# First self-attention of a four-layer perceiver: the order of VectorE's and TensorE's work at the end, and a doubling that moves to ScalarE

## The chip, the cores and the metric

The kernel runs on one core of a Trainium2 chip. The time is that of one launch in device microseconds (us); a measurement is the median of several launches. The engines are TensorE (PE in the profile, its weight loads PEld), VectorE (DVE), ScalarE (ACT), GpSimd (POOL) and SyncE (SP). Each runs its own queue of instructions in order, and they wait for each other through semaphores.

## The reference

The whole program is four layers of cross-attention, self-attention and feed-forward on x, 16 batches of 64 rows of 128 numbers. The change touches the first self-attention alone, which weighs by inverse squared distance. Cut to what matters, with q, k, v split into 16 heads of 8 numbers:

```python
qkv = x @ w_qkv + b_qkv                      # x: the layernorm of the running x
q, k, v = jnp.split(qkv, 3, axis=-1)
...
dot = jnp.einsum('bhid,bhjd->bhij', q, k)
q_norm_sq = jnp.sum(q * q, axis=-1, keepdims=True)
k_norm_sq = jnp.sum(k * k, axis=-1, keepdims=True)
vals = q_norm_sq + k_norm_sq.transpose(0, 1, 3, 2)
scores = dot * dot / (vals - 2.0 * dot + EPSILON) * SCORE_SCALE
mask = jnp.triu(jnp.ones((Lq, Lq), dtype=scores.dtype), k=1) * -1000000000.0
scores = scores + mask[None, None, :, :]
attn = jax.nn.softmax(scores, axis=-1)
out = jnp.einsum('bhij,bhjd->bhid', attn, v)
...
return out @ w_out + b_out                   # added to the running x
```

The kernel squares the dots, multiplies by the reciprocal of the distance `vals - 2.0 * dot + EPSILON`, adds the mask, subtracts the largest of a row and takes the exponential.

## The kernel before

The 16 batches are worked on in 8 pairs t = 0 to 7 (NT is 8; a pair fills the 128 partitions). In the stage's head TensorE makes keys and queries for two halves n of the pairs, in PSUM; VectorE adds the key's bias (L1583, `kT`); ScalarE adds the query's bias (L1511, `qT`) and squares the query (L1512, `qsq`); VectorE doubles and negates the query (L1588, `qm2`, which the profile prints as qm) and adds the small constant to the squares (L1590).

For each pair TensorE makes the dots (L1429, `dots`) and, in three parts, the squared distance (L1447, `far`): the squares of the queries, the doubled queries with the keys `Kb`, and ones with the squared keys `Ksq` (made by ScalarE in `key_squares`, L1527). ScalarE squares the dots (L1533). VectorE takes the reciprocal `R` of the distance (L1596, `invert`). GpSimd multiplies both and adds the mask (`mix`); for the last pair VectorE does this itself (L1609 and L1611 in `mix_and_shift`). VectorE finds the largest of each row (L1603, `find_max`), ScalarE takes exponentials (L1549, `exps`; for the last pair after a subtraction on VectorE, L1614, and as two operations, L1545). TensorE turns them in two halves of four turns (L1459, `turn`), ScalarE copies each half (L1556, `weights`), and TensorE sums with the values (L1466, `sums`). VectorE normalises the sums (L1621 and L1625, `normalise`), TensorE turns them (L1472, `turn_sums`), VectorE copies (L1631, `turned_sums`), TensorE multiplies by the output weights (L1476, `output`), and VectorE adds to x (L1637, `add`).

The order on each engine is written out by hand, in a loop over steps i whose body works on several pairs at once. In step i VectorE does invert(i), find_max(i-1), normalise(i-2), turned_sums(i-3) and add(i-4); in step 7 `mix_and_shift(7)` stands between the largest and normalise. TensorE's step i waits for add(i-5) (`y_added`), then does turn_sums(i-3), output(i-4), and in turns the dots and distances of pair i+1 with the two halves of turn(i-2), and last sums(i-2).

Stages are separated by barriers. Each stage takes its semaphores from a pool of 72 (`c.sem`); after a stage GpSimd clears each semaphore that it used (L89) and credits it with one (L81), while the other engines are already in the layernorm of the next stage. This stage uses 46: 9 in the layernorm, 3 for the bias row, 34 in `attention_distance_scores`.

Of the kernel before, what the change touches and what calls it, by code (L numbers as in the profile page):

```python
# [5 lines left out]
ALU = mybir.AluOpType  # L6
ACT = mybir.ActivationFunctionType
# [1293 lines left out]
def attention_distance_scores(c, Wqkv, bias, Wo):  # L1301
# [6 lines left out]
    with ExitStack() as st:  # L1308
# [25 lines left out]
        q_made, k_made, v_made = c.sem("q_made"), c.sem("k_made"), c.sem("v_made")  # L1334
        rows_ready, neg_ready = c.sem("rows_ready"), c.sem("neg_ready")
        q_ready, qsq_raw, q_forms = c.sem("q_ready"), c.sem("qsq_raw"), c.sem("q_forms")
        k_ready, v_ready, v_filled = c.sem("k_ready"), c.sem("v_ready"), c.sem("v_filled")
        pool_order, mask_ready, biased = c.sem("pool_order"), c.sem("mask_ready"), c.sem("x_biased")
        kb_ready, ksq_ready, dots_ready, far_ready = (c.sem(n) for n in ("kb_ready", "ksq_ready", "dots_ready", "far_ready"))
# [12 lines left out]
        def query_bank(n):  # L1352
            return psM[:] if n else psF[:, 0, 0, :]

        with nc.Block() as block:
# [44 lines left out]
            @block.tensor  # L1400
            def _(pe):
                def project(n):
                    cols = slice(n * HALF, n * HALF + HALF)
                    pe.matmul(key_bank(n), Wk, c.xnT[:, cols], start=True, stop=True).then_inc(k_made, 1)
                    pe.matmul(query_bank(n), Wq, c.xnT[:, cols], start=True, stop=True).then_inc(q_made, 1)

                def values(p):
                    out = psM if p % 2 == 0 else psT[:].rearrange("p a t -> p (a t)")
                    if p == 0:
                        pe.wait_ge(qsq_raw, 2 + ONE)  # L1410
                    elif p == 1:
                        pe.wait_ge(k_ready, 2 + ONE)
                    else:
                        pe.wait_ge(v_ready, 2 * (p - 1) + ONE)
                    for n in range(4):
                        own = c.xnT[:, (4 * p + n) * S:(4 * p + n) * S + S]
                        for e in range(2):
                            last = pe.matmul(out[rows(e), n * 128:n * 128 + 128], own, Wv, start=True, stop=True)
                    last.then_inc(v_made, 1)

                def dots(t):
                    pe.wait_ge(kb_ready, 2 * t + 2 + ONE)
                    pe.wait_ge(q_ready, t // 4 + 1 + ONE)
                    if t:
                        pe.wait_ge(squared, t + ONE)
                    for b in range(2):
                        own = slice(t * 128 + b * S, t * 128 + b * S + S)
                        for g in range(2):
                            last = pe.matmul(psD[rows(b), g, :], qT[rows(g), own], Kb[rows(g), t % 2, b], start=True,  # L1429
                                             stop=True)  # L1430
                    last.then_inc(dots_ready, 1)

                def far(t, part):
                    if part == 0:
                        pe.wait_ge(q_forms, 2 * (t // 4) + 2 + ONE)
                        if t == 0:
                            pe.wait_ge(rows_ready, 1 + ONE)
                        if t >= 2:
                            pe.wait_ge(inverted, t - 1 + ONE)
                    if part == 2:  # L1440
                        pe.wait_ge(ksq_ready, t + 1 + ONE)
                    for b in range(2):
                        own = slice(t * 128 + b * S, t * 128 + b * S + S)
                        for g in range(2):
                            q, k = [(qsq[rows(g), own], group_rows[rows(g)]), (qm2[rows(g), own], Kb[rows(g), t % 2, b]),
                                    (c.ones[rows(g), 0:S], Ksq[rows(g), t % 2, b])][part]
                            last = pe.matmul(psF[rows(b), t % 2, g, :], q, k, start=(part == 0), stop=(part == 2))  # L1447
                    if part == 2:
                        last.then_inc(far_ready, 1)

                def turn(t, half):
                    pe.wait_ge(e_ready, 2 * t + half + 1 + ONE)
                    if t == 0 and half == 0:
                        pe.wait_ge(v_ready, 8 + ONE)
                    elif t or half:
                        pe.wait_ge(pt_ready, 2 * t + half + ONE)
                    for a in range(4):
                        h = 8 * half + 2 * a
                        last = pe.transpose(psT[:, a, :], P[:, t % 3, h:h + 2, :].rearrange("p h k -> p (h k)"), c.ident[:])  # L1459
                    last.then_inc(turned, 1)  # L1460

                def sums(t):
                    pe.wait_ge(pt_ready, 2 * t + 2 + ONE)
                    for a in range(8):
                        for b in range(2):
                            last = pe.matmul(psO[rows(b), 2 * a:2 * a + 2, :], PT[:, t % 2, a, rows(b)],  # L1466
                                             V[:, 2 * t + b, a, :, :], start=True, stop=True)
                    last.then_inc(o_ready, 1)

                def turn_sums(t):  # L1470
                    pe.wait_ge(o_normed, t + 1 + ONE)
                    pe.transpose(psOT, O[:, t % 2].rearrange("p h v -> p (h v)"), c.ident[:]).then_inc(o_turned, 1)  # L1472

                def output(t):
                    pe.wait_ge(ot_ready, t + 1 + ONE)
                    pe.matmul(psY, OT[:, t % 2, :], Wo, start=True, stop=True).then_inc(y_ready, 1)  # L1476

                for n in range(2):
                    project(n)
                dots(0)  # L1480
                for part in range(3):
                    far(0, part)
                for p in range(4):
                    values(p)
                for i in range(NT + 4):
                    if i == 2:
                        pe.wait_ge(v_ready, 8 + ONE)
                    if i == 4:
                        pe.wait_ge(ot_ready, 1 + ONE)
                    elif i >= 5:  # L1490
                        pe.wait_ge(y_added, i - 4 + ONE)
                    if 0 <= i - 3 < NT:
                        turn_sums(i - 3)
                    if 0 <= i - 4 < NT:
                        output(i - 4)
                    for part in range(3):
                        if part == 0 and i + 1 < NT:
                            dots(i + 1)
                        if i + 1 < NT:
                            far(i + 1, part)  # L1500
                        if part < 2 and 0 <= i - 2 < NT:
                            turn(i - 2, part)
                    if 0 <= i - 2 < NT:
                        sums(i - 2)

            @block.scalar
            def _(act):
                def query(n):
                    cols = slice(n * HALF, n * HALF + HALF)
                    act.wait_ge(q_made, n + 1 + ONE)  # L1510
                    act.activation(qT[:, cols], query_bank(n), ACT.Identity, bias=bias[:, 0:1]).then_inc(q_ready, 1)  # L1511
                    act.activation(qsq[:, cols], query_bank(n), ACT.Square, bias=bias[:, 0:1]).then_inc(qsq_raw, 1)  # L1512

                def values(p):
                    src = psM[:] if p % 2 == 0 else psT[:].rearrange("p a t -> p (a t)")
# [63 lines left out]
            def _(dve):  # L1579
# [4 lines left out]

                def query_forms(n):
                    cols = slice(n * HALF, n * HALF + HALF)
                    dve.wait_ge(q_ready, n + 1 + ONE)
                    dve.tensor_scalar(qm2[:, cols], qT[:, cols], -2.0, None, ALU.mult).then_inc(q_forms, 1)  # L1588
                    dve.wait_ge(qsq_raw, n + 1 + ONE)
                    dve.tensor_scalar(qsq[:, cols], qsq[:, cols], EPS / 8, None, ALU.add).then_inc(q_forms, 1)  # L1590

# [10 lines left out]
                        dve.wait_ge(neg_ready, t - 1 + ONE)  # L1602
                    dve.reduce_max(mx[:, t % 2, :], P[:, t % 3], axis=X).then_inc(max_found, 1)  # L1603

                def mix_and_shift(t):
                    p, m = P[:, t % 3], mx[:, t % 2, :]
                    dve.wait_ge(squared, t + 1 + ONE)
                    dve.wait_ge(inverted, t + 1 + ONE)
                    dve.tensor_tensor(p, p, R[:, t % 2], ALU.mult).then_inc(mixed, 1)  # L1609
                    dve.wait_ge(mixed, t + 1 + ONE)  # L1610
                    dve.tensor_tensor(p, p, bc(mask[:], [128, H, S]), ALU.add).then_inc(masked, 1)  # L1611
                    find_max(t)
                    dve.wait_ge(max_found, t + 1 + ONE)
                    dve.tensor_tensor(p, p, bc(m.rearrange("p (h a) -> p h a", a=1), [128, H, S]), ALU.subtract  # L1614
                                      ).then_inc(shifted, 1)
# [26 lines left out]
                for i in range(NT + 4):  # L1642
                    if i < NT:
                        invert(i)
                    if 0 <= i - 1 < NT - 1:
                        find_max(i - 1)
                    if i == NT - 1:
                        mix_and_shift(i)
                    if 0 <= i - 2 < NT:
                        normalise(i - 2)  # L1650
                    if 0 <= i - 3 < NT:
                        turned_sums(i - 3)
                    if 0 <= i - 4 < NT:
                        add(i - 4)
                dve.wait_ge(y_added, NT + ONE)


# [2076 lines left out]
```

## Time and profile before

| | us |
|---|---|
| median of 3 runs | 4374.75 |
| lowest and highest of them | 4373.93, 4376.27 |
| profiled execution | 4374.6 |
| its span | 4372.8 |
| this stage in it, behind the bias row | 454.9 to 556.0 |

In the rows below, times count from the span's start. A row of a timeline stands for one instruction or several like it: start, length, engine, line of the kernel, what it writes and reads, how many, and in brackets how long the engine was idle before and who ended that.

### The profile page before, as it was taken

Reading aid. Unit: us, or ns where it says so; the run is one execution under the profiler, and the core shown is the slowest. Engines: PE = TensorE matmul, PEld = TensorE weight load, DVE = VectorE, ACT = ScalarE, POOL = GpSimd, SP = SyncE. Lnnn points to the kernel's source line nnn. Section 1 sums busy time; section 2 is a strip of 40 time slices with the busy share of each in tenths; the row PEclk is TensorE's granted clock in tenths of the full one; section 3 lists DMA queues with packets and bytes.
Section 4 is the critical chain, followed back from the end, with each engine's and each line's share of the span. In section 5 each row is a group of like instructions: output and inputs, shape, how many; then the busy total and the mean of one; then the engine's idle time right before and its main releaser. Section 6 shows DMA issues by size and latency. Waiting matters only on the chain. (4 is left out here: it accounts for less than half of the span.)

```text
span 4372.8 us, 71369 instructions
## 1 busy us (share of the span) xinstructions
PE 3492.3 (80%) x25855; PEld 2823.6 (65%) x25855; DVE 3406.9 (78%) x5454; ACT 2810.9 (64%) x4654; POOL 1036.8 (24%) x1058
## 2 busy tenths in 40 slices
PE   6445739999999688999999985777777777777787
PEld 3334327999999566899999852555555555555576
DVE  5675767877877633877777656999999999999844
ACT  3112516666666444666666533999999999999832
POOL 0000503111210201221121011444444444444310
PEclk9555869999999898999999987999999999999988
DMA  8743011111110111111111001000000000000000
GB/s 279 102 66 100 4 40 39 39 31 39 39 31 16 24 42 58 32 38 31 32 38 31 18 11 41 16 16 16 31 16 16 16 16 31 16 16 9 1 23 18
DMA packets 186345, 161.32 MB, mean 37 GB/s; under 512 B 7996, under 2 KB 174092, under 8 KB 185996
## 3 DMA queue, kind: packets, MB, share of 16 engines
q1 hardware_dynamic: 182604, 142.83, 12.4%
q10 hardware_dynamic: 3392, 13.93, 0.9%
q8 instruction: 207, 3.39, 0.3%
q14 instruction: 142, 1.16, 0.1%
HBM read 127.36 MB, written 20.20 MB: 34 GB/s over the span
## 5 line engine op out<-in xcount | busy, mean ns | idle before, releaser
L538 PEld LDWEIGHTS psU<-ctxN,ST 128*128 128x128 f32 x6656 | 852.5, 191 | 98.1 <-issue 39.2
L538 PE MATMUL psU<-ctxN,ST 128*128 128x129 f32 x6656 | 866.7, 275 | 20.5 <-issue 20.5
L1170 DVE MAX8 top<-pairs 128x8 f32<-128x801 f32 (+1 forms) x512 | 709.1, 1406 | 4.5
L624 ACT ACTIVATE ST<-ST 128x512 f32<-128x512 f32 (+1 forms) x832 | 513.3, 625 | 165.3 <-DVE ST L726 161.5
L1135 POOL TENSOR_TENSOR P<-P,EX 128x1601 f32<-128x1601 f32 x128 | 459.7, 3591 | 544.0 <-ACT P L1045 544.0
L939 PE MATMUL psU<-ctxN,PT 128*128 128x129 f32 (+1 forms) x3328 | 432.1, 282 | 167.7 <-ACT PT L1053 167.5
L726 DVE TENSOR_TENSOR ST<-ST,psB 128x512 f32<-128x512 f32 (+1 forms) x832 | 556.3, 677 | 2.8 <-PE psB L557 2.7
L712 DVE TENSOR_TENSOR psA<-psA,ST 128x512 f32<-128x512 f32 x640 | 446.6, 698 | 136.8 <-ACT ST L616 69.5
L939 PEld LDWEIGHTS psU<-ctxN,PT 128*128 128x128 f32 (+1 forms) x3328 | 397.1, 194 | 190.0 <-ACT PT L1053 189.7
L1175 DVE MATCH_REPLACE8 pairs<-top,pairs 128x801 f32<-128x801 f32 (+1 forms) x384 | 482.3, 1256 | 0.0
L917 PE MATMUL psS<-KT,stat 128*128 128x512 f32 (+1 forms) x1024 | 389.4, 523 | 16.6 <-DVE pairs L1154 15.8
L526 PE MATMUL psS<-statL,ctxH 128*128 128x512 f32 x832 | 392.2, 471 | 6.3 <-ACT ST L616 2.9
L616 ACT ACTIVATE ST<-psS,key_bias 128x512 f32<-128x512 f32 (+1 forms) x416 | 283.9, 682 | 145.0 <-PE psS L526 140.0
L619 ACT ACTIVATE ST<-psS 128x512 f32<-128x512 f32 (+1 forms) x416 | 246.5, 592 | 166.5 <-PE psS L526 161.0
L526 PE MATMUL psS<-statH,ctxH 128*128 128x512 f32 x832 | 330.5, 397 | 0.0
L526 PE MATMUL psS<-statH,ctxL 128*128 128x512 f32 x832 | 327.3, 393 | 0.0
L917 PEld LDWEIGHTS psS<-KT,stat 128*128 128x128 f32 x1024 | 190.0, 196 | 211.8 <-issue 210.8
L927 PE MATMUL psT<-ident,P 128*128 128x128 f32 (+1 forms) x1664 | 253.2, 281 | 89.9 <-ACT KT L997 72.3
L927 PEld LDWEIGHTS psT<-ident,P 128*128 128x128 f32 (+1 forms) x1664 | 193.0, 143 | 152.6 <-ACT KT L997 86.5
L656 POOL CAST ctxH<-ctxM 128x1601 fp32r<-128x1601 f32 x30 | 45.6, 1520 | 1011.4 <-DVE ctxM L685 1011.4
L1053 ACT ACTIVATE PT<-psT 128x512 f32<-128x512 f32 (+1 forms) x512 | 240.0, 509 | 18.8 <-PE psT L927 18.7
L1029 ACT ACTIVATE sides<-SS,top 128x1601 f32<-128x1601 f32 x128 | 208.1, 1626 | 33.9 <-DVE top L1170 33.8
(508 smaller groups left out, 6224.7 us busy)
## 6 DMA issues: line engine op xcount, KB each, us to landing
ctxT<-ctxT_scratch SPq DMA_DIRECT2D x48, 800.5 KB, 5.0
ctxN<-in_ctx SPq DMA_DIRECT2D x48, 768.0 KB
ctxT_scratch<-trn ACTq DMA_DIRECT2D x16, 800.5 KB
nat<-in_ctx SPq DMA_DIRECT2D x16, 768.0 KB
dist_scratch<-dd SPq DMA_DIRECT2D x8, 800.5 KB
skewed<-in_ctx SPq DMA_DIRECT2D x8, 768.0 KB
ctx_late<-in_ctx SPq DMA_DIRECT2D x8, 768.0 KB
room<-skewed SPq DMA_DIRECT2D x28, 201.0 KB, 4.2
```

The costliest lines, as they stand in the source:

```text
L526: last = pe.matmul(psS[:, i % RING, :], x[:, u // 2 % 2, o:o + 128], q[:, p % 2, heads, queries], start=(n_pass == 0), stop=(n_pass == 2))
L538: last = pe.matmul(psU[:, q, 0:D + 1], ST[0:n, i % SLOTS, q * 128:q * 128 + 128], ctxN[0:n, j, k, 0:D + 1], start=(k == 0 and q % 2 == 0), ...
L616: act.activation(ST[0:n, i % SLOTS, :], psS[0:n, i % RING, :], ACT.Identity, bias=key_bias[0:n, col:col + 1]).then_inc(copied, 1)
L624: act.activation(ST[0:n, i % SLOTS, :], ST[0:n, i % SLOTS, :], ACT.Exp).then_inc(exp_done, 1)
L712: dve.tensor_tensor(psA[:], psA[:], cell, ALU.max).then_inc(folded, 1)
L726: dve.tensor_tensor(cell, cell, psB[0:n, :], ALU.subtract).then_inc(shifted, 1)
L917: last = pe.matmul(psS[:, o:o + w], stat[:, b % 2, 2 * n:2 * n + 2, :], KT[:, b % 2, o:o + w], start=True, stop=True)
L927: last = pe.transpose(psT[0:w, j, (k % 4) * 128:(k % 4) * 128 + 128], P[:, t % 2, o:o + w], c.ident[:])
L939: last = pe.matmul(psU[:, 0:D + 1], PT[0:w, t % 2, k, :], ctxN[0:w, t // TB % 2, k, 0:D + 1], start=(k == 0), stop=(k == NC - 1))
L1135: pool.tensor_tensor(P[:, j, :], P[:, j, :], EX[:, j, :], ALU.mult).then_inc(p_ready, 1)
L1170: dve.max(top[:, j, 8 * n:8 * n + 8], pairs[:, j, 0:width]).then_inc(listed, 1)
L1175: dve.match_replace(pairs[:, j, 0:width], top[:, j, 8 * n:8 * n + 8], pairs[:, j, 0:width], LOW).then_inc(listed, 1)
```

## The change

Three edits. On ScalarE, `query(n)` now doubles and negates the query itself, from SBUF, after its two operations on the bank; VectorE's `query_forms` keeps only the addition to the squares. The second part of `far` waits for a new semaphore, `q_doubled`, and the first part for half as many steps of `q_forms` as before. On VectorE, step 7 normalises pair 5 first, then mixes the last pair, does turned_sums(4) and add(3), and only then finds the last pair's largest and subtracts it. On TensorE, in steps 8 and 9 the first half of turn(i-2) stands ahead of the wait for the add, of turn_sums and of output.

```diff
-                        pe.wait_ge(q_forms, 2 * (t // 4) + 2 + ONE)
+                        pe.wait_ge(q_forms, t // 4 + 1 + ONE)
...
+                    if part == 1:
+                        pe.wait_ge(q_doubled, t // 4 + 1 + ONE)
...
                 for i in range(NT + 4):
                     if i == 2:
                         pe.wait_ge(v_ready, 8 + ONE)
+                    if i - 2 < NT <= i:
+                        turn(i - 2, 0)
...
                     for part in range(3):
+                        if part == 0 and i >= NT:
+                            continue
...
                     act.activation(qsq[:, cols], query_bank(n), ACT.Square, bias=bias[:, 0:1]).then_inc(qsq_raw, 1)
+                    act.wait_ge(q_ready, n + 1 + ONE)
+                    act.activation(qm2[:, cols], qT[:, cols], ACT.Copy, scale=-2.0).then_inc(q_doubled, 1)
...
                 def query_forms(n):
                     cols = slice(n * HALF, n * HALF + HALF)
-                    dve.wait_ge(q_ready, n + 1 + ONE)
-                    dve.tensor_scalar(qm2[:, cols], qT[:, cols], -2.0, None, ALU.mult).then_inc(q_forms, 1)
                     dve.wait_ge(qsq_raw, n + 1 + ONE)
...
-                    if i == NT - 1:
-                        mix_and_shift(i)
                     if 0 <= i - 2 < NT:
                         normalise(i - 2)
+                    if i == NT - 1:
+                        mix(i)
                     if 0 <= i - 3 < NT:
                         turned_sums(i - 3)
                     if 0 <= i - 4 < NT:
                         add(i - 4)
+                    if i == NT - 1:
+                        find_max(i)
+                        shift(i)
```

VectorE's rows in its step 7, before, from the last reciprocal on (R is the reciprocal of the distance, P the scores, mx the largest, li and O the normalised sums, OT their turned copy):

```order
L1596 RECIPROCAL R<-psF 128x1024
L1603 TENSOR_REDUCE mx<-P 128x16
L1609 TENSOR_TENSOR P<-P,R 128x1024
L1611 TENSOR_TENSOR P<-P,mask 128x1024
L1603 TENSOR_REDUCE mx<-P 128x16
L1614 TENSOR_TENSOR P<-P,mx 128x1024
L1621 RECIPROCAL li<-psM 128x16
L1625 TENSOR_TENSOR O<-psM,li 128x128
L1631 COPY OT<-psM 128x128
L1637 TENSOR_TENSOR x<-x,psM 128x128
```

The same place in the changed kernel, whose line numbers are higher by 5 to 9:

```order
L1603 RECIPROCAL R<-psF 128x1024
L1610 TENSOR_REDUCE mx<-P 128x16
L1630 RECIPROCAL li<-psM 128x16
L1634 TENSOR_TENSOR O<-psM,li 128x128
L1616 TENSOR_TENSOR P<-P,R 128x1024
L1618 TENSOR_TENSOR P<-P,mask 128x1024
L1640 COPY OT<-psM 128x128
L1646 TENSOR_TENSOR x<-x,psM 128x128
L1610 TENSOR_REDUCE mx<-P 128x16
L1623 TENSOR_TENSOR P<-P,mx 128x1024
```

The normalisation of pair 5 moved ahead of all four operations on the last pair's scores, the copy and the add to x ahead of two of them.

TensorE's rows of steps 8 and 9, before, behind the sums of pair 5 (psM<-ident,O is turn_sums, psM<-Wo,OT output, psT<-ident,P a turn, psM<-V,PT the sums):

```order
L1466 MATMUL psM<-V,PT 64x18 x16
L1472 MATMUL psM<-ident,O 128x128
L1476 MATMUL psM<-Wo,OT 128x128
L1459 MATMUL psT<-ident,P 128x128 x8
L1466 MATMUL psM<-V,PT 64x18 x16
L1472 MATMUL psM<-ident,O 128x128
L1476 MATMUL psM<-Wo,OT 128x128
L1459 MATMUL psT<-ident,P 128x128 x8
L1466 MATMUL psM<-V,PT 64x18 x16
```

And in the changed kernel:

```order
L1469 MATMUL psM<-V,PT 64x18 x16
L1462 MATMUL psT<-ident,P 128x128 x4
L1475 MATMUL psM<-ident,O 128x128
L1479 MATMUL psM<-Wo,OT 128x128
L1462 MATMUL psT<-ident,P 128x128 x4
L1469 MATMUL psM<-V,PT 64x18 x16
L1462 MATMUL psT<-ident,P 128x128 x4
L1475 MATMUL psM<-ident,O 128x128
L1479 MATMUL psM<-Wo,OT 128x128
L1462 MATMUL psT<-ident,P 128x128 x4
L1469 MATMUL psM<-V,PT 64x18 x16
```

The first four of each eight turns moved ahead of the turned sums and the output.

ScalarE's rows of the head in the changed kernel (before, the two rows that write qm_62, the doubled queries, are not there):

```order
L1518 ACTIVATE qT<-psF,bias 128x512
L1519 ACTIVATE qsq<-psF,bias 128x512
L1521 ACTIVATE qm_62<-qT 128x512
L1518 ACTIVATE qT<-psM,bias 128x512
L1519 ACTIVATE qsq<-psM,bias 128x512
L1521 ACTIVATE qm_62<-qT 128x512
L1536 ACTIVATE Ksq<-Kb 128x1024
L1542 ACTIVATE P<-psD 128x1024
```

The second doubling stands ahead of the first key squares, Ksq.

## Rows read from the trace of the kernel before

**Rows 1.** Stretches: the stage's head, middle and end, and one in a late stage.

```profile
core 0: us, PE busy (x) PEld busy (x) DVE busy (x) ACT busy (x) POOL busy (x), PEclk, DMA share, GB/s
454.50:465.65 11.15, 10.32 (x42) 3.70 (x44) 6.92 (x6) 4.71 (x7) 8.94 (x13) 0.73 0.00 0
465.65:538.70 73.05, 51.91 (x541) 25.48 (x539) 68.92 (x40) 52.95 (x154) 47.08 (x27) 0.86 0.01 1
538.70:556.00 17.30, 11.19 (x91) 8.82 (x91) 2.65 (x11) 3.42 (x6) 0.00 (x0) 0.50 0.00 0
...
2897.60:2901.00 3.40, 3.40 (x7) 1.47 (x6) 3.37 (x4) 2.77 (x6) 3.40 (x2) 0.50 0.00 0
```

**Rows 2.** Timeline of VectorE in the head.

```profile
459.41 2.76 DVE L1588 TENSOR_SCALAR qm<-qT 128x512 f32<-128x512 f32 x1 [1.67 <-ACT qT L1511]
...
465.65 6.56 DVE L1596 RECIPROCAL R<-psF 128x1024 f32<-128x1024 f32 x1
```

**Rows 3.** Timeline of TensorE in the head.

```profile
462.78 1.09 PE L1447 MATMUL psF<-group_rows,qsq 64*64 64x512 f32 x8 [0.43 <-DVE qsq L1590]
...
464.54 1.04 PE L1447 MATMUL psF<-Ksq,ones 64*64 64x512 f32 x8
```

**Rows 4.** Timeline of TensorE at the end.

```profile
522.62 1.11 PE L1466 MATMUL psM<-V,PT 128*64 128x18 f32 x32
...
531.11 1.90 PE L1466 MATMUL psM<-V,PT 128*64 128x18 f32 x32 [0.69 <-ACT PT L1556]
538.75 0.47 PE L1472 MATMUL psM<-ident,O 128*128 128x128 f32 x1 [5.75 <-DVE x L1637]
...
539.45 1.06 PE L1459 MATMUL psT<-ident,P 128*128 128x128 f32 x4
541.29 1.09 PE L1459 MATMUL psT<-ident,P 128*128 128x128 f32 x4 [0.78 <-ACT PT L1556]
...
546.74 1.06 PE L1459 MATMUL psT<-ident,P 128*128 128x128 f32 x4
...
550.35 1.90 PE L1466 MATMUL psM<-V,PT 128*64 128x18 f32 x32 [0.69 <-ACT PT L1556]
```

**Rows 5.** Timeline of VectorE at the end.

```profile
531.75 1.16 DVE L1603 TENSOR_REDUCE mx<-P 128x16 f32<-128x1024 f32 x1
532.83 1.21 DVE L1609 TENSOR_TENSOR P<-P,R 128x1024 f32<-128x1024 f32 x1
...
536.59 1.23 DVE L1614 TENSOR_TENSOR P<-P,mx 128x1024 f32<-128x1024 f32 x1
...
545.01 0.26 DVE L1621 RECIPROCAL li<-psM 128x16 f32<-128x16 f32 x1 [6.31 <-PE psM L1466]
```

**Rows 6.** Timeline of ScalarE at the end.

```profile
533.20 3.93 ACT L1549 ACTIVATE P<-P,nmx 128x64 f32<-128x64 f32 x16
540.55 0.60 ACT L1556 ACTIVATE PT<-psT 128x512 f32<-128x512 f32 x1 [3.42 <-PE psT L1459]
...
542.91 1.14 ACT L1545 ACTIVATE P<-P 128x512 f32<-128x512 f32 x2
```

**Rows 7.** Instructions of line 1545: shortest, median, longest in ns.

```profile
L1545 ACT ACTIVATE P<-P x2: 618/620/621, 542.9 to 543.4; 128x512 f32<-128x512 f32 x2
```

**Rows 8.** Timeline of ScalarE in the head.

```profile
461.37 0.69 ACT L1511 ACTIVATE qT<-psM,bias 128x512 f32<-128x512 f32 x1 [1.41 <-PE psM L1405]
...
462.52 1.06 ACT L1527 ACTIVATE Ksq<-Kb 128x1024 f32<-128x1024 f32 x1
```

**Rows 9.** Timeline of GpSimd in the head.

```profile
459.88 2.02 POOL L1387 MEMSET V<- 128x2304 f32 x1
```

**Rows 10.** Timeline of VectorE in the next stage.

```profile
556.51 0.87 DVE L175 BATCH_NORM_STATS2 ln_stats<-x 128x6 f32<-128x128 f32 x4 [0.51 <-PEq L1355]
...
564.46 1.32 DVE L2984 TENSOR_REDUCE s<-w 128x70 f32<-128x1120 f32 x1 [3.31 <-PEq L153]
```

**Rows 11.** Timeline of GpSimd in the next stage.

```profile
563.60 0.34 POOL L168 MEMSET w<- 32x128 f32 x2 [35.26 <-issue]
```

**Rows 12.** The page's first line.

```profile
span 4372.8 us, 71369 instructions
```

More of the change, by code:

```diff
@@ L1336, in attention_distance_scores @@
         q_ready, qsq_raw, q_forms = c.sem("q_ready"), c.sem("qsq_raw"), c.sem("q_forms")
+        q_doubled = c.sem("q_doubled")
         k_ready, v_ready, v_filled = c.sem("k_ready"), c.sem("v_ready"), c.sem("v_filled")
@@ L1603, in find_max, with mix @@
                     dve.reduce_max(mx[:, t % 2, :], P[:, t % 3], axis=X).then_inc(max_found, 1)
-                def mix_and_shift(t):
-                    p, m = P[:, t % 3], mx[:, t % 2, :]
+                def mix(t):
+                    p = P[:, t % 3]
                     dve.wait_ge(squared, t + 1 + ONE)
@@ L1611, in mix_and_shift, with shift @@
                     dve.tensor_tensor(p, p, bc(mask[:], [128, H, S]), ALU.add).then_inc(masked, 1)
-                    find_max(t)
+                def shift(t):
+                    p, m = P[:, t % 3], mx[:, t % 2, :]
                     dve.wait_ge(max_found, t + 1 + ONE)
```

## The prediction

> **What bounds the kernel now.** The stages run one after another with a barrier between them, so a microsecond that leaves this stage leaves the whole time. I read the stage in three stretches from the table of stretches [rows 1]. In its head (11.15 us) TensorE is busy for 10.32 us. In its middle (73.05 us) VectorE is busy for 68.92 us, mostly with reciprocals of 6.55 us each: VectorE is the bound there. In its end (17.30 us) no engine is: TensorE 11.19, ScalarE 3.42, VectorE 2.65 us. That is a chain, where each engine waits for the next, and the clock granted to TensorE is 0.50, its lower level of 1.2 GHz.
>
> Then I read the timelines of the engines at the two ends. In the head the first reciprocal starts at 465.65 [rows 2], right behind the third group of far matmuls, which started at 464.54. The first group had started at 462.78, after 0.43 us of idle TensorE that the row puts down to VectorE's biased squares [rows 3]. VectorE was late with these because its doubling of the queries, 459.41 with 2.76 us, stood ahead of them [rows 2].
>
> At the end the row to see is TensorE's 538.75: 5.75 us idle, ended by VectorE's add to x [rows 4]. That add stands in VectorE's queue behind four operations on the last pair's scores, 532.83 to 537.82 [rows 5], while the sums it has to do with were complete at 533.01 (531.11 and 1.90 [rows 4]). Behind it TensorE runs the turned sums, the output, and only then the turns (539.45). So ScalarE, whose exponentials of pair 6 began at 533.20 and took 3.93 us, copies the first turned half at 540.55 after 3.42 us idle [rows 6]. From there to the end everything is serial.
>
> **The head.** ScalarE gets two operations, 128x512 from SBUF to SBUF. The nearest row is the exponential of that shape, 0.62 us [rows 7]; queued behind another it costs ScalarE about 0.57. The first doubling falls into the 1.41 us that ScalarE idled before the second query copy at 461.37 [rows 8], and costs nothing. The second stands ahead of the key squares of pair 0, which started at 462.52 and took 1.06 [rows 8]: they start at about 463.09 and end at 464.15.
>
> VectorE's biased squares can start at 459.96, when ScalarE's raw squares end (461.37 less the 1.41 idle). Even if they take as long as the doubling that stood there, 2.76 us, they end at 462.72, as before. The doubling ended at 462.17, 0.27 us after GpSimd's fill of V (459.88 and 2.02, [rows 2, 9]); I take the same end for the squares. Then the first far group follows the dots with nothing between, at 462.35, and the third could start 1.76 us later at 464.11 (464.54 less 462.78). It has to wait for the key squares until about 464.18. The head gives 464.54 - 464.18 = **0.36 us**. TensorE's and ScalarE's value steps follow on without a gap, and the middle starts earlier as a whole.
>
> From both sides: at most 0.43, the idle time that is taken away; at worst ScalarE's doubling takes 2.76 us like VectorE's. Then the first ends at 462.7, the query copy is 1.3 late, and the key squares start 4 us late, which makes the third group some 3.2 us late: a loss of 3 us. I take 0.62, the row of the same engine, shape and memories.
>
> The 2.76 us came beside GpSimd work, and ended with it. The Trainium skill, SBUF — State Buffer, section Who interferes with whom, says that a VectorE operation of this kind and GpSimd lock one pair of ports against each other for a whole instruction, while ScalarE waits for nobody. By that rule the head's sum stays at the gain; by the row of VectorE it would be the loss of 3 us.
>
> **The end, first lead.** VectorE's largest of pair 6 ends at 532.91 (531.75 and 1.16 [rows 5]), and the sums of pair 5 are there at 533.01, so normalise(5) starts at 533.05 with a wait of about 0.15. Its reciprocal, 0.26 in the row at 545.01 [rows 5], and a product like it take 0.50. The two operations of mix(7) then start at 533.55 instead of 532.83, and take 1.25 each (three starts from 532.83 to 536.59 [rows 5]), the second a little less since nothing waits for it. The copy OT and the add to x follow, half of the four short operations that lie between 537.82 and 538.7. So add(3) ends at about 536.45 instead of 538.7. The last pair's largest and subtraction come after it: the subtraction ends at about 538.85, where it ended at 537.82.
>
> Who waits for that? Only ScalarE's exponentials of pair 7, and these stand behind the copies of pair 6. TensorE now takes the first half's turns of pair 6 ahead of its wait on the add: half of the exponentials is done at about 533.20 + 3.93 / 2 = 535.2, and four turns take 1.06 [rows 4], until 536.4. ScalarE copies that half right after its exponentials, at about 537.1, where it did at 540.55: **3.45 us** earlier. Turned sums and output (0.70 us, 538.75 to 539.45) fit between 536.5 and the second half's turns at 537.85 (537.1 + 0.60 + the 0.14 that lies between 541.15 and 541.29 [rows 4, 6]). Second copy, sums(6) and normalise(6) follow as before. The exponentials of pair 7, 542.91 before, come at about 539.4, and the subtraction is done 0.5 us ahead of them.
>
> **The end, second lead.** Before, sums(6) end at 545.0 (the releaser of VectorE's 545.01 [rows 5]), and the turns of pair 7 start at 546.74 [rows 4]: between them lie VectorE's four short operations and two matmuls. Now these turns follow sums(6) at once, and the short operations run beside the turns and the copy (1.06 + 0.60 + 0.18 us). That gives 546.74 - 545.0 = **1.74 us**. From the sums at 550.35 [rows 4] on nothing changes.
>
> Bounds of the end: at least the first lead without the second, 3.45; at most both plus the faster clock of the second rival.
>
> **What the new semaphore costs.** q_doubled is one more semaphore for GpSimd to clear and credit after the stage. The next stage's first VectorE work is at 556.51, but GpSimd reaches its first fill at 563.60, 7.09 us later, and VectorE goes on past the barrier only at 564.46 [rows 10, 11]. Between lie 46 semaphores (counted in the code of this stage), so one costs 7.09 / 46 = 0.15 us, and it lies on the path: **-0.15 us**.
>
> **Sum.** 0.36 + 3.45 + 1.74 - 0.15 = 5.40 us. The profiled execution took 4374.6 us (its span is 4372.8 [rows 12]), so 4369.2; the median of the three runs, 4374.75, stands 0.15 higher than the profiled execution. 0.2%, about what a measurement of this kernel can tell from no change, is 8.7 us.
>
> **Rivals.**
> - *Only the first lead pays.* If the last pair's subtraction comes late, ScalarE holds the exponentials of pair 7 and the second lead waits for them. By the rows it has 0.5 us before they are held and about 1.3 more before the turns are. 4374.6 - 0.36 - 3.45 + 0.15 = 4370.9.
> - *TensorE's clock rises at the end*, since its work now lies closer. The sums took 1.11 us at 522.62, when the granted clock was at the higher level, and 1.90 at 531.11 [rows 4]. Two sums would give 1.6 and four turns of 1.06, halved less some fixed part, 1.8: 4365.8. Against it: TensorE was busy for 11.19 of 17.30 us there and was granted 0.50 throughout [rows 1]. The Trainium skill, TensorE: Matmul & The Clock Gate, Part 4, says that transposes do not count as busy in the same way; by that rule the turns that are moved do not raise the clock, and the trace agrees so far (0.50).
> - *The change does not do it*: normalise(5) waits for late sums with mix(7) queued behind it, and all the end moves with it. The sums come 0.1 us after VectorE is free; they would have to come 5 us later. 4374.6.
> - *Slower*: all later stages start 5.4 us earlier against the changes of TensorE's clock, and meet more half-speed stretches. One such stretch in a late stage lasted 3.40 us with TensorE busy throughout [rows 1]; it costs at most half of that, 1.7 us, where TensorE is the bound. From four more stretches the kernel is slower (5.4 / 1.7 = 3.2), from nine by 0.2%: 4374.6 - 5.4 + 6.8 = 4376. Against it: three runs lie within 2.34 us.
>
> **How the numbers follow.** The forecast, both leads, 0.72; one lead alone 0.12; the faster clock 0.08; no effect 0.05; slower 0.03. The time is the forecast's, 4369.2. The range takes in a single lead and a head that loses 3 us less its own 0.36 (4372.6), and nearly the faster clock: 4365.4 to 4373. Faster by over 0.2% (below 4365.9) has 0.08, slower by over 0.2% 0.02, the rest, 0.90, is within.
>
> **What would show it.** The 5.75 us before TensorE's turned sums of pair 5 shrink to well under 1, with four turns ahead of them; ScalarE's 3.42 us before the copy of pair 6 disappear; normalise(7) comes some 5.3 us earlier, the first reciprocal 0.36; both doublings on ScalarE take 0.62. It is wrong if ScalarE's doublings are long, if the exponentials of pair 7 wait for VectorE, or if the stage is 5 us shorter and the whole time is not.

## The result and the profile after

| | before | after |
|---|---|---|
| median, us (20 runs each, one chip) | 4375.66 | 4367.24 |
| lowest and highest, us | 4370.64, 4382.03 | 4362.25, 4373.33 |
| profiled execution, us | 4374.6 | 4362.8 |
| its span, us | 4372.8 | 4361.1 |

The ratio is 0.998, with a 95% interval of 0.9974 to 0.9987. The median fell by 8.4 us, 0.19%: just inside the 0.2% and in the range, 2 us below the forecast. The interval stands for 5.7 to 11.4 us, so the sum of 5.40 lies just under it. The profiled pair differs by 11.8 us, more than twice the sum.

The stage itself did what the sum says. Its length, from the first BATCH_NORM_STATS2 of its layernorm to that of the next stage, went from 109.87 to 104.30 us. It started 1.23 us earlier in this execution, so 1.23 is taken off every difference of positions below. First the stretches of the changed kernel: head, middle, and as end the last 17.30 us up to the last add to x, as in [rows 1].

```profile
core 0: us, PE busy (x) PEld busy (x) DVE busy (x) ACT busy (x) POOL busy (x), PEclk, DMA share, GB/s
453.20:464.14 10.94, 10.43 (x42) 3.57 (x44) 3.92 (x5) 5.70 (x9) 8.67 (x13) 0.72 0.00 0
464.14:531.90 67.76, 51.72 (x541) 25.37 (x539) 63.56 (x34) 49.25 (x139) 47.00 (x27) 0.89 0.01 1
531.90:549.20 17.30, 11.48 (x91) 8.77 (x91) 8.02 (x18) 7.05 (x22) 0.00 (x0) 0.50 0.00 0
```

The middle is 5.29 us shorter (73.05 - 67.76). In the end VectorE is busy for 8.02 instead of 2.65 us and ScalarE for 7.05 instead of 3.42: work that stood ahead of the chain now runs beside it. The clock is 0.50, as before.

The head, on VectorE, on ScalarE and on GpSimd:

```profile
458.76 2.18 DVE L1597 TENSOR_SCALAR qsq<-qsq 128x512 f32<-128x512 f32 x1 [2.25 <-ACT qsq L1519]
...
461.52 0.41 DVE L1597 TENSOR_SCALAR qsq<-qsq 128x512 f32<-128x512 f32 x1
464.14 6.56 DVE L1603 RECIPROCAL R<-psF 128x1024 f32<-128x1024 f32 x1 [2.21 <-PE psF L1450]
```

```profile
458.62 0.63 ACT L1521 ACTIVATE qm<-qT 128x512 f32<-128x512 f32 x1
...
461.35 0.63 ACT L1521 ACTIVATE qm<-qT 128x512 f32<-128x512 f32 x1
461.88 1.05 ACT L1536 ACTIVATE Ksq<-Kb 128x1024 f32<-128x1024 f32 x1
```

```profile
458.64 2.02 POOL L1388 MEMSET V<- 128x2304 f32 x1
```

ScalarE's doublings are short. VectorE's first squares took over the place and the fate of its doubling: they ended at 460.94. Against [rows 2], 465.65 less 464.14 less 1.23 makes the first reciprocal 0.28 us earlier. In the kernel before, VectorE's own second squares were a second limit on it:

```profile
464.32 1.26 DVE L1590 TENSOR_SCALAR qsq<-qsq 128x512 f32<-128x512 f32 x1
```

They ended at 465.58, when the third far group did too (464.54 and 1.04 [rows 3]). Earlier far matmuls alone would not have started the reciprocal earlier. With the doublings gone from VectorE's queue this second limit is gone too, and the reciprocal now waits for TensorE alone (2.21 us idle).

The end, on TensorE:

```profile
529.63 1.90 PE L1469 MATMUL psM<-V,PT 128*64 128x18 f32 x32 [0.69 <-ACT PT L1565]
533.79 1.11 PE L1462 MATMUL psT<-ident,P 128*128 128x128 f32 x4 [2.27 <-ACT P L1558]
535.00 0.47 PE L1475 MATMUL psM<-ident,O 128*128 128x128 f32 x1
...
536.27 1.09 PE L1462 MATMUL psT<-ident,P 128*128 128x128 f32 x4 [0.37 <-ACT PT L1565]
538.04 1.90 PE L1469 MATMUL psM<-V,PT 128*64 128x18 f32 x32 [0.69 <-ACT PT L1565]
539.87 1.12 PE L1462 MATMUL psT<-ident,P 128*128 128x128 f32 x4
...
543.54 1.90 PE L1469 MATMUL psM<-V,PT 128*64 128x18 f32 x32 [0.69 <-ACT PT L1565]
```

Of the 5.75 us of [rows 4] ahead of the turned sums of pair 5 nothing is left: 535.00 has no idle time. The turns that lead wait 2.27 us for ScalarE's exponentials, and the turns of pair 7 follow the sums of pair 6 at once (539.87). On VectorE and ScalarE:

```profile
536.11 1.22 DVE L1623 TENSOR_TENSOR P<-P,mx 128x1024 f32<-128x1024 f32 x1
539.99 0.26 DVE L1630 RECIPROCAL li<-psM 128x16 f32<-128x16 f32 x1 [2.66 <-PE psM L1469]
...
545.49 0.26 DVE L1630 RECIPROCAL li<-psM 128x16 f32<-128x16 f32 x1 [4.52 <-PE psM L1469]
...
549.71 0.87 DVE L175 BATCH_NORM_STATS2 ln_stats<-x 128x6 f32<-128x128 f32 x4 [0.51 <-PEq L1356]
...
557.80 1.32 DVE L2996 TENSOR_REDUCE s<-w 128x70 f32<-128x1120 f32 x1 [3.46 <-PEq L153]
```

```profile
535.55 0.57 ACT L1565 ACTIVATE PT<-psT 128x512 f32<-128x512 f32 x1
537.89 1.14 ACT L1554 ACTIVATE P<-P 128x512 f32<-128x512 f32 x2
```

Normalise(6) went from 545.01 [rows 5] to 539.99: 5.02 less 1.23 less the head's 0.28 leaves 3.51. ScalarE's 3.42 us of idle time [rows 6] are gone (535.55). The last pair's subtraction ended at 537.33, 0.56 ahead of its exponentials. Normalise(7) is at 545.49, where before it was at 552.29, which adds 1.78:

```profile
552.29 0.26 DVE L1621 RECIPROCAL li<-psM 128x16 f32<-128x16 f32 x1 [6.31 <-PE psM L1466]
```

At the start of the next stage VectorE goes on past the barrier 557.80 - 549.71 = 8.09 us behind its first work, where it was 7.95 [rows 10].

So 5.57 us in the stage less some 0.15 behind it: 5.42, and the sum said 5.40. The question for the experiments is the rest of the measured gain.

### The profile page after: what moved, and what is told of

Same layout as the page of the kernel before. It is cut to its first block and busy times, and to the rows that moved or that the text cites. A ratio compares the mean times of both kernels' runs of the same rounds, so it can differ in the third digit from the quotient of the medians.

```text
span 4361.1 us, 71371 instructions
## 1 busy us (share of the span) xinstructions
PE 3496.2 (80%) x25855; PEld 2823.1 (65%) x25855; DVE 3401.8 (78%) x5452; ACT 2811.4 (64%) x4656; POOL 1038.1 (24%) x1058
```

## The experiments

The expectations name theories by letters. A: each term of the sum stands as worked out. B: what the whole gains beyond it comes from later stages, because they start earlier against the changes of TensorE's clock. C: only the stage's own terms are the change's, and the rest is scatter. The times beside a run are medians, ratios are against runs of the kernel before that were taken beside it, and "mean" is the difference of the means with its standard error. Stage lengths are from each run's profiled execution: this stage, the feed-forward stage behind it, and the cross-attention behind that.

| run | this stage | feed-forward | cross-attention | span |
|---|---|---|---|---|
| before | 109.87 | 82.96 | 824.31 | 4372.8 |
| after | 104.30 | 81.72 | 821.50 | 4361.1 |
| e1_head | 109.46 | 83.11 | 821.49 | 4367.2 |
| e2_normalise | 107.59 | 81.63 | 825.11 | 4369.3 |
| e3_turns | 106.06 | 82.99 | 824.46 | 4369.4 |
| e4_late_end | 109.56 | 82.27 | 822.15 | 4368.8 |
| e5_copy | 110.18 | 83.63 | 824.72 | 4375.0 |
| e6_ten_semaphores | 111.98 | 83.36 | 824.82 | 4379.1 |
| e7_shared | 104.30 | 81.69 | 821.55 | 4365.4 |
| e8_tail | 103.47 | 81.95 | 821.84 | 4369.2 |
| e9_copy_again | 111.92 | 83.13 | 821.56 | 4372.5 |
| e10_after_again | 104.20 | 81.65 | 824.28 | 4367.5 |

**e1_head: the doubling alone.** The kernel before with the edits of the head.

```diff
+        q_doubled = c.sem("q_doubled")
...
-                        pe.wait_ge(q_forms, 2 * (t // 4) + 2 + ONE)
+                        pe.wait_ge(q_forms, t // 4 + 1 + ONE)
...
+                    if part == 1:
+                        pe.wait_ge(q_doubled, t // 4 + 1 + ONE)
...
+                    act.wait_ge(q_ready, n + 1 + ONE)
+                    act.activation(qm2[:, cols], qT[:, cols], ACT.Copy, scale=-2.0).then_inc(q_doubled, 1)
...
-                    dve.wait_ge(q_ready, n + 1 + ONE)
-                    dve.tensor_scalar(qm2[:, cols], qT[:, cols], -2.0, None, ALU.mult).then_inc(q_forms, 1)
```

> Only the doubling moves to ScalarE; VectorE's and TensorE's order at the end is that of before. Measured is the stage's length, from the first VectorE work of its layernorm to that of the next stage's (109.87 us before, 104.30 after). Theory A, each edit pays where the prediction put it: 109.6 (0.28 less, as the first reciprocal came 0.28 earlier after), and 0.15 more in the next stage for the one semaphore, so the whole time is 0.1 less than before, no difference that can be told. Rival, the doubling is what gives most of the 5.6: 104 to 106. Rival on the 3 us by which the whole time fell more than the stage did: if moving code and semaphores alone does it, the whole time is some 3 us less here too.

The stage is 0.41 us shorter, the barrier 0.15 later (8.10 against 7.95). The time is 4372.85 against 4377.91, ratio 0.9992 (0.9983 to 1.0001), mean -3.76 ± 1.22. The stage agrees with A, and the doubling is not where most of the gain comes from. The time fell by some 3 us more than the stage did, as the last rival expected. e5 shows what such a difference is worth.

**e2_normalise: VectorE's order alone.**

```diff
+                    if 0 <= i - 2 < NT:
+                        normalise(i - 2)
                     if i == NT - 1:
-                        mix_and_shift(i)
-                    if 0 <= i - 2 < NT:
-                        normalise(i - 2)
+                        mix(i)
...
+                    if i == NT - 1:
+                        find_max(i)
+                        shift(i)
```

> Only VectorE's order in step 7 is the new one; TensorE keeps the turned sums and the output ahead of the turns. Theory A: the add to x that TensorE waits for ends 2.25 us earlier, the turns of pair 6 come 2.25 earlier, and the second lead is not there: stage 107.6. Rival, the leads of TensorE give everything and VectorE's order is not needed: 109.9. Rival, VectorE's order gives all of the first lead: 106.4.

The stage is 107.59, 2.28 shorter: the add comes earlier, but the turns still stand behind it. TensorE's row of the turned sums of pair 5 shows what is left of the 5.75 us:

```profile
538.04 0.48 PE L1472 MATMUL psM<-ident,O 128*128 128x128 f32 x1 [3.47 <-DVE x L1639]
```

5.75 - 3.47 = 2.28, the whole gain. The time is 4372.6, ratio 0.9994 (0.9985 to 1.0002), mean -4.21 ± 1.05.

**e3_turns: TensorE's order alone.**

```diff
+                    if i - 2 < NT <= i:
+                        turn(i - 2, 0)
...
+                        if part == 0 and i >= NT:
+                            continue
```

> Only TensorE's turns lead in steps 8 and 9; VectorE still works on the last pair's scores ahead of normalise(5). Theory A: the first half of pair 6 is turned and copied 3.5 us earlier, but the second half stands behind the turned sums and the output, which wait for the add to x as before, so the second half's turns start behind them at 539.45 in before's time instead of 541.29: 1.84 less; and the second lead is 1.75: stage 106.3, so the two parts do not add up (2.25 and 3.6 are more than 5.3). Rival, the lead alone gives all: 104.6.

The stage is 106.06, 3.81 shorter. TensorE's rows:

```profile
535.81 1.12 PE L1459 MATMUL psT<-ident,P 128*128 128x128 f32 x4 [2.27 <-ACT P L1553]
...
539.29 0.48 PE L1472 MATMUL psM<-ident,O 128*128 128x128 f32 x1 [2.36 <-DVE x L1641]
```

The turns lead, but the second half still stands behind the late add, with 2.36 us idle. The two orders alone gain 2.28 and 3.81; together they gain 5.29 (3.51 and 1.78), not 6.09. Each removes part of the same wait. From normalise(6) to normalise(7) are 5.50 us here (549.18 - 543.68), as in the changed kernel (545.49 - 539.99), and 7.28 before: TensorE's order alone has the whole second lead, 1.78, and 2.03 of the first. The time is 4371.41, ratio 0.9992 (0.9983 to 1.0), mean -4.48 ± 1.04.

**e4_late_end: the changed kernel with the stage as long as before.** It adds a reciprocal at the end of the stage whose result nothing uses.

```diff
+                dve.reciprocal(R[:, 0].rearrange("p h k -> p (h k)")[:, 0:844],
+                               R[:, 0].rearrange("p h k -> p (h k)")[:, 0:844]).then_inc(y_added, 1)
+                dve.wait_ge(y_added, NT + 1 + ONE)
```

> The changed kernel with one reciprocal of 844 columns on VectorE at the stage's end, which computes nothing that is used and holds the end by about 5.4 us. Everything behind the stage then stands where it stood in the kernel before against the stage's start. The whole time fell by 8.4 us where the stage and its semaphore gave 5.4. Theory B, the other 3 us come from later stages meeting TensorE's clock at other places since they start 5.4 us earlier: this kernel is as slow as before, within 1.5 us. Rival, they come from the changed program itself (its code lies elsewhere): this kernel is 3 us faster than before. Rival, they are scatter of the runs: as before within 1.5 us too, and the kernels with one part alone lie off their stage's gain by as much, to both sides.

The stage is 109.56, and the feed-forward stage, 82.27, lies between those of before and after. The time is 4373.04, ratio 0.999 (0.9982 to 0.9999), mean -3.98 ± 1.26. B expected it to be as slow as before within 1.5 us and missed. But the next run shows that a comparison itself moves by 2.4 ± 1.3 us, so this doesn't refute B on its own. The feed-forward stage's last matmuls, to which the last two runs come back, took 2.94 us here, behind a stage of nearly the old length, where before they took 5.33:

```profile
634.39 2.94 PE L3082 MATMUL pg<-wT,hT 128*128 128x128 f32 x24 [0.68 <-ACT hT L3108]
```

**e5_copy: the kernel before, unedited, as a run of its own.**

> The kernel before, unchanged, run as if it were another. It shows what no change at all looks like: theory B (the 3 us behind the stage, and the 4 us of the kernels that only moved the doubling or kept the stage's length, are clock and load times of later stages, which differ from run to run) lets it differ from before by up to 2 us in the median, with later stages in its profile up to 3 us longer or shorter than in the profile of before. Rival, later stages are the same from run to run and only a changed program moves them: every stage within 0.5 us of before.

The time is 4376.53 against 4377.18, ratio 0.9992 (0.9983 to 1.0001), mean -2.4 ± 1.31. Its stages differ from those of before by up to 0.97 us (a late one, 1523.80 against 1522.83; this one by 0.31). Nothing was changed, so this is what a comparison and a single profile leave uncertain. The means of -3.8, -4.2, -4.5 and -4.0 of e1 to e4 can't be read to better than some 2 us.

**e6_ten_semaphores: the price of a semaphore.** The kernel before with ten that nobody uses.

```diff
+        spare = [c.sem(f"spare_{n}") for n in range(10)]
```

> The kernel before with ten semaphores more in the stage's list, which nobody uses. GpSimd clears and credits 56 instead of 46. Theory A: it reaches its first fill in the next stage 1.5 us later, counted from that stage's first VectorE work (7.09 us before), and VectorE passes the barrier 1.5 us later (7.95 before), so the next stage is 1.5 longer as far as TensorE's clock lets one see. Rival, the clearing is hidden and the barrier waits for something else: 7.95 as before. The whole time then is 1.5 more, or the same.

GpSimd's first fill and VectorE's first work past the barrier, in the next stage:

```profile
568.25 0.34 POOL L168 MEMSET w<- 32x128 f32 x2 [37.52 <-issue]
```

```profile
559.67 0.87 DVE L175 BATCH_NORM_STATS2 ln_stats<-x 128x6 f32<-128x128 f32 x4 [0.51 <-PEq L1356]
...
569.11 1.32 DVE L2985 TENSOR_REDUCE s<-w 128x70 f32<-128x1120 f32 x1 [4.80 <-PEq L153]
```

Behind that stage's start the fill now comes at 568.25 - 559.67 = 8.58 us and VectorE's work at 569.11 - 559.67 = 9.44, where they were 7.09 and 7.95 [rows 10, 11]: +1.49 for ten, 0.149 for one, all of it on VectorE's path. The time is 4379.55, ratio 1.0006 (0.9997 to 1.0015), mean +2.39 ± 0.97. The term of the sum stands. The feed-forward stage is only 0.40 longer than before in this profile (83.36 against 82.96), because its last matmuls took 2.94 us instead of 5.33, with the order of before in the stage ahead of it:

```profile
638.85 2.94 PE L3068 MATMUL pg<-wT,hT 128*128 128x128 f32 x24 [0.68 <-ACT hT L3094]
```

**e7_shared: the changed kernel without the new semaphore.** The doublings are counted on `q_ready`.

```diff
-        q_doubled = c.sem("q_doubled")
...
-                    pe.wait_ge(q_ready, t // 4 + 1 + ONE)
+                    pe.wait_ge(q_ready, 2 * (t // 4) + 1 + ONE)
...
-                        pe.wait_ge(q_doubled, t // 4 + 1 + ONE)
+                        pe.wait_ge(q_ready, 2 * (t // 4) + 2 + ONE)
...
-                    act.wait_ge(q_ready, n + 1 + ONE)
+                    act.wait_ge(q_ready, 2 * n + 1 + ONE)
-                    act.activation(qm2[:, cols], qT[:, cols], ACT.Copy, scale=-2.0).then_inc(q_doubled, 1)
+                    act.activation(qm2[:, cols], qT[:, cols], ACT.Copy, scale=-2.0).then_inc(q_ready, 1)
```

> The changed kernel, with the doubling counted on q_ready (copy and doubling each add one, the waits ask for twice as much), so that the new semaphore is gone. Stage as after, 104.3; the next stage's barrier 0.15 earlier, 7.95 behind its first VectorE work as before instead of 8.09 after. If the time that fell behind the stage came with the new semaphore, this kernel is some 3 us slower than after; by theory A and B it is as after, within 1.5 us.

The stage is 104.30 as after, and the barrier is back at 7.96. The time is 4369.53, ratio 0.9982 (0.9973 to 0.999), mean -7.92 ± 1.11: not told apart from the changed kernel, as 0.15 us can't be. The extra gain isn't tied to the semaphore.

**e8_tail: e7 with a third lead.** In the tail VectorE does turned_sums(6), add(5) and add(6) ahead of normalise(7), and TensorE output(6) ahead of sums(7).

```diff
+                    if i == NT + 1:
+                        pe.wait_ge(y_added, i - 3 + ONE)
+                        output(i - 3)
+                        pe.wait_ge(y_added, i - 2 + ONE)
...
-                    if 0 <= i - 2 < NT:
+                    if 0 <= i - 2 < NT and i != NT + 1:
...
+                    if i == NT + 1:
+                        add(i - 3)
+                        normalise(i - 2)
```

> e7_shared, and the last pairs' small work taken off the chain: in step 9 VectorE copies the turned sums of pair 6 and adds pairs 5 and 6 to x ahead of normalise(7), in the 4.5 us in which it waits for the sums of pair 7, and TensorE makes the output of pair 6 ahead of these sums. The sums of pair 7 then start about 0.35 later, since the add of pair 6 reads the same bank, and behind them only normalise, turn, copy, output and add of pair 7 are left: 1.1 less. Stage 103.5 against 104.3. Rival, the chain behind the sums keeps its length, since each step waits for the next engine anyway: 104.6.

VectorE's rows at the end:

```profile
549.42 0.26 DVE L1633 RECIPROCAL li<-psM 128x16 f32<-128x16 f32 x1 [2.00 <-PE psM L1468]
...
550.63 0.29 DVE L1643 COPY OT<-psM 128x128 f32<-128x128 f32 x1 [0.63 <-PE psM L1474]
...
551.87 0.29 DVE L1649 TENSOR_TENSOR x<-x,psM 128x128 f32<-128x128 f32 x1 [0.95 <-PE psM L1478]
552.67 0.87 DVE L175 BATCH_NORM_STATS2 ln_stats<-x 128x6 f32<-128x128 f32 x4 [0.51 <-PEq L1355]
```

From normalise(7) to the next stage are 3.25 us (552.67 - 549.42) instead of 4.22 (549.71 - 545.49), and the stage is 103.47. The time is 4367.11, ratio 0.9977 (0.9968 to 0.9986), the lowest of all, though its total isn't told apart from e7 or the changed kernel. Only the stage shows the 0.83 us: 0.97 behind normalise(7), less 0.14 by which that starts later.

**e9_copy_again and e10_after_again: both kernels once more, side by side.** No edit in either.

> The kernel before, unchanged, once more beside the next one. The first copy's runs had a mean 2.4 us (standard error 1.3) below those of before. Theory C: that is an offset or scatter of the comparison itself; this copy lies between 4 below and 1 above, and the changed kernel beside it lies 5.4 below this copy, not 8.6. Rival, later stages really gain some 3 us from the change: this copy lies on before and the changed kernel 8 to 9 below it.

> The changed kernel, unchanged, beside the copy of the kernel before. Stage 104.3 again by every theory. Theory C: 5.4 below the copy (within 1.6, the error of such a difference). Rival: 8 to 9 below it. In its profile I look at when the loads of the second cross-attention's weights and context have landed behind that stage's start (14.5 to 14.6 us in four of the kernels with the doubling on ScalarE and 15.2 in the fifth; 15.0 to 16.5 without): by a rival these come earlier in the changed kernel, 14.5 here and 15 to 16 in the copy; by theory C they scatter in both.

The copy took 4375.53, ratio 1.0002 (0.9994 to 1.0011) against 4374.48; the changed kernel 4367.64, ratio 0.9984 (0.9975 to 0.9993), and its mean lies 7.56 ± 1.14 below the copy's. C's 5.4 within 1.6 misses that, and the rival's 8 to 9 is within its error. The copy lies on before, as the rival had it (mean +0.43 ± 1.11). Of all runs of both kernels that were taken side by side, 31 of the changed and 52 of the unchanged one, the means differ by 7.96 ± 0.69 us. The loads of the cross-attention went against the rival: the last landed 14.76 us behind the stage's start in the changed kernel and 14.51 in the copy. Three more things can be read from the profiles.

*The cross-attention is scatter.* TensorE's last matmuls of that stage, in the copy and then in the changed kernel:

```profile
1458.16 3.84 PE L575 MATMUL psY<-N,UT 128*128 128x128 f32 x32 [0.69 <-ACT UT L631]
```

```profile
1450.38 5.47 PE L575 MATMUL psY<-N,UT 128*128 128x128 f32 x32 [0.69 <-ACT UT L631]
```

The same 32 matmuls take 3.84 us at a granted clock of 1.00 and 5.47 at 0.68, and here they are short in the copy (stage 821.56) and long in the changed kernel (824.28): the reverse of the first pair (824.31 and 821.50). They are 1.63 of the stage's 2.72 us. So 2.8 of the first pair's 11.8 us are not the change's.

*The feed-forward stage tells the two kernels apart, but not by the new order as such.* Its last matmuls before, after and in both runs of this pair:

```profile
632.90 5.33 PE L3067 MATMUL pg<-wT,hT 128*128 128x128 f32 x24 [0.68 <-ACT hT L3093]
```

```profile
627.24 2.94 PE L3079 MATMUL pg<-wT,hT 128*128 128x128 f32 x24 [0.68 <-ACT hT L3105]
```

```profile
635.02 5.43 PE L3067 MATMUL pg<-wT,hT 128*128 128x128 f32 x24 [0.68 <-ACT hT L3093]
```

```profile
628.63 2.94 PE L3079 MATMUL pg<-wT,hT 128*128 128x128 f32 x24 [0.68 <-ACT hT L3105]
```

Their stretches, before and then after, show the granted clock at the lower level and at the higher one:

```profile
632.90:638.20 5.30, 5.30 (x24) 5.14 (x24) 0.00 (x0) 0.00 (x0) 0.00 (x0) 0.52 0.00 0
```

```profile
627.20:630.20 3.00, 2.94 (x24) 2.75 (x24) 0.00 (x0) 0.00 (x0) 0.00 (x0) 1.00 0.00 0
```

The matmuls gain 2.39 us (5.33 - 2.94), the stage 1.24 (82.96 - 81.72), so 1.15 is lost again within it, 0.15 of that for the semaphore. In the table the changed kernel, e7 and e8 have 81.65 to 81.95, the kernel before and its copies 82.96 to 83.63, without overlap. But e2, whose stage is 2.28 us shorter, has the short form, and e3, 3.81 shorter, the long one. e4 and e6 have matmuls of 2.94 us too: e4 behind a stage of nearly the old length, e6 with the old order and ten unused semaphores, whose 1.49 us are in its 83.36. So neither the length of the stage before it nor the new order decides alone. In the twelve profiles it goes with where the clock's changes lie against the stage: the granted clock rises to 1.00 for the last time 76.8 to 78.8 us behind the stage's start in the seven with matmuls of 2.94 us, ahead of them, and 81.4 to 82.6 in the five with 5.33 to 5.49 us, at their end.

*The unchanged kernel's own stage has a longer form.* It took 109.87, 110.18 and 111.92 us. A stretch of the copy in which about half of the loss arises, and the same stretch before (both stages start at 446.64):

```profile
480.00:491.00 11.00, 8.95 (x62) 3.18 (x59) 8.33 (x3) 8.59 (x24) 10.08 (x6) 0.54 0.01 1
```

```profile
480.00:491.00 11.00, 7.06 (x69) 3.06 (x63) 8.98 (x6) 8.86 (x25) 10.08 (x6) 0.84 0.01 1
```

TensorE is busier by 1.9 us with fewer instructions, at a clock of 0.54 instead of 0.84. VectorE's next reciprocal starts 1.10 us later (491.91 against 490.81), another 0.97 is lost before the one at 509.52 (507.45 before), and the stage ends 2.05 us later. e6 has it too (111.98). The changed kernel's stage took 104.30 and 104.20 us. The first half of the loss arises over 40 us ahead of the first operation that the new order moves (normalise of pair 5, at 537.73 before), so of the three edits only the head's could bear on it.

## Why the prediction was right in its stage and short in the whole

- **The head, 0.36:** 0.28, and 0.41 and 0.47 in e10 and e1, where the first reciprocal comes 18.60 and 18.54 us behind the stage's start instead of 19.01. The first squares ended 0.28 us behind GpSimd's fill (458.64 + 2.02 = 460.66), as the doubling had ended 0.27 behind it, and the first far group, at 461.00, came 0.06 behind them without a wait. The third far group started 0.33 us earlier (462.98 against 464.54 less 1.23) and took 1.09 us instead of the 1.04 of [rows 3]. The prediction named the far matmuls as what held the first reciprocal and left out VectorE's own second squares, which ended at the same time; the same edit shortened both. The loss of 3 us is excluded: ScalarE's doublings took 0.63, and one of them ran beside that fill. The Trainium skill, SBUF — State Buffer, section Who interferes with whom, has a VectorE operation of this kind and GpSimd wait for each other at a shared pair of ports for whole instructions, and ScalarE for nobody. The rows agree: VectorE's first squares took 2.18 us and the second ones, begun when the next fill had 0.08 us left, 0.41.
- **The first lead, 3.45:** 3.51. **The second, 1.74:** 1.78. The slack of the last pair's subtraction, 0.5, was 0.56. By e2 and e3 the second lead needs TensorE's order alone, and the first needs both: VectorE's order alone has 2.28 of it, TensorE's alone 2.03.
- **The semaphore, 0.15:** 0.14 (8.09 less 7.95), 0.15 in e1, and 0.149 by e6.
- **The rivals.** A single lead, a change without effect and a rising clock at the end are excluded by the rows: both leads came, and the clock stayed at 0.50. *Slower* had the right kind of mechanism and the wrong sign: the next stage did meet other clock levels, and gained by them.
- **The whole, 5.40:** short. The step that failed is the assumption under the sum that outside this stage only the semaphore's 0.15 us changes. Feed-forward and this stage together are 192.83, 193.81 and 195.05 us in the three profiles of the unchanged kernel, 193.9 on average, and 186.02 and 185.85 in the two of the changed one: 8.0 us, the 7.96 ± 0.69 measured. The feed-forward stage's own averages are 83.24 and 81.69, a gain of 1.56 and, with the semaphore's 0.15 in it, of 1.7 by the clock. This stage's are 110.66 and 104.25, 6.4, which is the pair's 5.57 and 0.8 of the unchanged kernel's longer form. So the 8.0 are the sum's 5.4, 1.7 and 0.8. Only the 5.4 is shown to be the doing of the three edits.

What stays open: whether the change keeps its stage from that longer form or the two profiles merely didn't show it, and what sets where the clock changes in the next one. B is supported in kind (a later stage's clock gives some of the gain), but a start that is earlier by more does not gain more: e3 with 3.81 us has matmuls of 5.36 us, e2 with 2.28 and e4 with 0.31 have 2.94. That the time lay within the range is partly luck. The range reached down to 4365.4 for a faster clock at the end of this stage, which did not come, and the 2.6 us from elsewhere happened to fit into it.

## What to carry to other kernels

When an engine in a serial tail waits for an operation that stands in another queue behind unrelated work, move both: the operation ahead on its engine, and on the waiting engine whatever doesn't need it ahead of the wait. Here either alone gave 2.3 or 3.8 us of the 5.3. Judge each term by its rows in the stage, and run an unchanged copy beside the change before reading a few microseconds in the whole: here the same kernel's stages differ by up to 3.2 us from one execution to the next (the cross-attention, 824.72 and 821.56).

## What the runs showed of the hardware that was not expected

- The same unchanged kernel's cross-attention stage took 824.3, 824.7 and 821.6 us. In the long form its last 32 matmuls ran partly at the lower clock (5.46 us), in the short one at the higher (3.84). That is not all of it: in e2's stage of 825.11 they took 3.84 too. In twelve profiles the long form went with loads that had landed 14.76 us or more behind the stage's start, the short form with 14.60 or less; one, e4, with 15.23 and 822.15, doesn't fit.
- A semaphore cost 0.149 us at the end of a stage, though no engine waited for it or counted it: ten moved the next stage's barrier by 1.49 us.
- The granted clock in one stage differed with small edits in the stage before it: 24 matmuls took 2.94 instead of 5.33 us behind the new order, and 2.94 as well behind the old order with ten unused semaphores. By what way, no run shows.
